# The rotation's sum moved from VectorE to GpSimd, and six more score-maximum tiles run during the projection

**Profiler page.** The page is one execution under the profiler, slowest core; times in us unless marked ns, Lnnn a source line. Parts: engine busy times, 40 slices in busy tenths (PEclk is TensorE's granted clock), DMA queues, the critical chain, the costliest instruction groups (busy, mean ns, idle before and its releaser), DMA issues.

```text
span 896.6 us, 13306 instructions
## 1 busy us (share of the span) xinstructions
PE 823.7 (92%) x4876; PEld 583.2 (65%) x4876; DVE 538.9 (60%) x871; ACT 444.9 (50%) x585; POOL 343.4 (38%) x392
## 2 busy tenths in 40 slices
PE   0799998999989999898899999998989999999998
PEld 0588777877868778533443444432768888888886
DVE  5778888887635787966888888881561111112232
ACT  6877777777515232324778887788221111111110
POOL 5787888879921175610434443222100000000000
PEclk9899999999999999976999999999999999999999
DMA  7334334334447121313101111000202222224555
GB/s 192 129 136 141 141 146 183 141 141 151 167 158 269 38 71 59 101 30 97 37 11 29 37 38 37 3 1 2 94 1 94 94 94 94 97 97 150 200 202 192
DMA packets 38538, 91.85 MB, mean 102 GB/s; under 512 B 12478, under 2 KB 21438, under 8 KB 31308
## 3 DMA queue, kind: packets, MB, share of 16 engines
q1 hardware_dynamic: 38460, 91.01, 29.9%
q10 hardware_dynamic: 16, 0.01, 0.0%
HBM read 62.29 MB, written 28.45 MB: 101 GB/s over the span
## 4 chain that ended last, share of the span: by engine, by line
PE 61%; DVE 17%; issue 7%; ACT 7%; POOL 6%; DMA 1%; SPq 0%; DVEq 0%; POOLq 0%; ACTq 0%
PE ps L1403 8%; PE ps L1404 7%; PE ps L1405 7%; DVE maxima L1234 6%; PE ps L1635 6%; PE ps L1558 5%; PE ps L1423 4%; PE ps L1425 4%; PE ps L1424 4%; PE ps L1617 3%; ACT lines L883 2%; DVE ps L1089 2%; DVE ps L1085 2%; POOL w_scaled L707 2%; ACT probs L1015 1%
## 5 line engine op out<-in xcount | busy, mean ns | idle before, releaser
L1234 DVE TENSOR_REDUCE maxima<-ps 128x1 f32<-128x512 f32 (+3 forms) x320 | 183.1, 629 | 33.4 <-PE ps L1564 24.3
L1015 ACT ACTIVATE probs<-ps,qk_unscale 128x1024 f32<-128x1024 f32 (+1 forms) x192 | 164.7, 897 | 68.3 <-PE ps L1617 66.7
L1403 PE MATMUL ps<-xT_hi,wT 128*128 128x512 f32 x448 | 180.1, 402 | 11.7 <-DVE wT L1097 5.9
L1404 PE MATMUL ps<-xT_hi,wT 128*128 128x512 f32 x448 | 177.1, 395 | 0.0
L1405 PE MATMUL ps<-xT_lo,wT 128*128 128x512 f32 x448 | 176.9, 395 | 0.0
L1105 DVE TENSOR_TENSOR hid<-silu_g,ps 128x512 f32<-128x512 f32 (+1 forms) x56 | 38.3, 684 | 137.9 <-PE ps L1405 137.2
L1558 PE MATMUL ps<-stack_k,stack_q 48*128 48x512 f16 (+3 forms) x384 | 105.9, 343 | 6.7 <-DVE maxima L1234 5.1
L837 POOL TENSOR_SCALAR_AFFINE_SELECT probs<-probs 128x256 f32<-128x256 f32 x128 | 52.2, 408 | 153.4 <-ACT probs L1015 153.3
L1403 PEld LDWEIGHTS ps<-xT_hi,wT 128*128 128x128 f32 x448 | 85.8, 191 | 32.3 <-DVE wT L1097 8.5
L897 ACT ACTIVATE silu_g<-ps 128x512 f32<-128x512 f32 x56 | 33.1, 592 | 136.3 <-PE ps L1405 136.2
L1405 PEld LDWEIGHTS ps<-xT_lo,wT 128*128 128x128 f32 x448 | 85.8, 191 | 18.5
(11 more groups left out here) (138 smaller groups left out, 1374.7 us busy)
## 6 DMA issues: line engine op xcount, KB each, us to landing
wT<-weights_split SPq DMA_DIRECT2D x35, 1024.0 KB, 4.8
weights_split<-wT SPq DMA_DIRECT2D x21, 1024.0 KB, 3.9
codes<-in_L_ffn_gate_q SPq DMA_DIRECT2D x14, 256.0 KB, 2.9
codes<-in_L_ffn_up_q SPq DMA_DIRECT2D x14, 256.0 KB, 3.4
codes<-in_L_ffn_down_q SPq DMA_DIRECT2D x14, 256.0 KB, 3.0
raw_w<-in_L_attn_qkv_w SPq DMA_DIRECT2D x4, 768.0 KB, 6.0
stack_q<-qk_rows SPq DMA_DIRECT2D x42, 64.0 KB
stack_k<-qk_rows SPq DMA_DIRECT2D x42, 64.0 KB
```

The lines of the kernel that those rows point to most:

```text
L1015: act.activation(probs[step % 3][pair][:, :, c:HALF], ps[:, 2 * pair:2 * pair + 2, c:HALF], ACT.Exp, scale=qk_unscale[:, 1:2]).then_inc(ex ...
L1234: dve.tensor_reduce(maxima[:, c // BANK, st, heads[0]:heads[-1] + 1:2], ps[:, side_bank(item), 0:len(heads) * width].rearrange("p (j n) -> ...
L1403: pe.matmul(bank, w[0], xT_hi[:, kt, cols], start=kt == 0, stop=False)
L1404: pe.matmul(bank, w[1], xT_hi[:, kt, cols], start=False, stop=False)
```

**Timings so far.**

| what | value |
|---|---|
| median of 3 runs | 898.16 us (898.11 to 898.61) |
| the profiled execution's own time | 898.36 us |
| its span | 896.6 us |
| PE busy | 823.7 us (92%) |
| DVE busy | 538.9 us (60%) |
| ACT busy | 444.9 us (50%) |
| POOL busy | 343.4 us (38%) |
| granted clock of TensorE, mean | 0.971 |

**Reference program.**

```python
x = x + 0.5 * _L0_ffn_ref(_layernorm(x), ...)
x = x + _L0_attn_ref(_layernorm(x), ...)
x = x + 0.5 * _L0_ffn_ref(_layernorm(x), ...)

def _L0_attn_ref(hidden_states, qkv_w, qkv_b, out_w, out_b):
    qkv = hidden_states @ qkv_w + qkv_b
    q, k, v = jnp.split(qkv, 3, axis=-1)            # each to (b, s, 32, 16)
    q = _rope(q, cos, sin)      # [x1*cos - x2*sin, x2*cos + x1*sin]
    k = _rope(k, cos, sin)
    scores = jnp.einsum('bqhd,bkhd->bhqk', q, k) * scale
    scores = scores + (1.0 - causal) * MASK_VAL
    probs = jax.nn.softmax(scores, axis=-1)
    ctx = jnp.einsum('bhqk,bkhd->bqhd', probs, v).reshape(b, s, e)
    return ctx @ out_w + out_b
```

**Change tried.** The sum of cosine and sine products moves from VectorE's program to GpSimd's, right behind the cosine product of the same unit and ahead of the low half of the unit before. In the plan four tiles, in place of three, follow each of the last five units, and 24 tiles, in place of 18, lie in the projection; 16 stay for the first three steps of the attention.

```diff
         for i in range(5):
-            QKV_PLAN += [("qk", 11 + i)] + leading[3 * i:3 * i + 3]
-        LED = 18
-        QKV_PLAN += [("v", 5), ("max_rows", 0, 0)] + leading[15:17] + [("v", 6)] + leading[17:LED] + [("v", 7)]
+            QKV_PLAN += [("qk", 11 + i)] + leading[4 * i:4 * i + 4]
+        LED = 24
+        QKV_PLAN += [("v", 5), ("max_rows", 0, 0)] + leading[20:22] + [("v", 6)] + leading[22:LED] + [("v", 7)]
...
+            def rope_sum(i):
+
+                pool.wait_ge(cos_done, i + 1)
+                pool.wait_ge(sin_done, i + 1)
+                pool.tensor_tensor(turned[i % 3][:, :], turned[i % 3][:, :], by_cos[i % 2][:, :], ALU.add).then_inc(rope_done, 1)
+
...
             by_cosine(0)
+            rope_sum(0)
             for i in range(1, QK_UNITS):
                 by_cosine(i)
+                rope_sum(i)
                 if i == QK_UNITS - 1:
                     negate_max(0, 0)
                 rope_lo(i - 1)
...
-            def rope_sum(i):
-
-                dve.wait_ge(cos_done, i + 1)
-                dve.wait_ge(sin_done, i + 1)
-                dve.tensor_tensor(turned[i % 3][:, :], turned[i % 3][:, :], by_cos[i % 2][:, :], ALU.add).then_inc(rope_done, 1)
-
...
                 if kind == "qk":
                     i = at_item[0]
                     shuffle(i)
-                    if i > 0:
-                        rope_sum(i - 1)
                     by_sine(i)
-                    if i == QK_UNITS - 1:
-                        rope_sum(i)
```

**Outcome.** Change in run time: +1.1%.

The changed kernel takes 907.38 us, the median of six executions (904.21 to 915.47), against 898.38 us before in the same comparison (897.13 to 899.57). The ratio is 1.0114, with an interval of 1.0092 to 1.0135. The forecast was 894.4 us and faster. The profiled execution took 904.83 us, and its span is 903.1 us, 6.5 us longer than before.

A forecast was written before the change was run, and what follows sets the result against it. DVE was taken to set the pace of the projection's second half and the first attention group. Gains of 0.5 us in the projection and 3.3 at the start of attention sum to 3.8, giving 894.4 us, range 888.8 to 898.0.

The forecast's parts named there:

- beside the first ten units VectorE's room is worth nothing: Projection: of sixteen sums only the last six, 7.9 us, lie where DVE limits; beside the first ten PE runs almost gapless.
- run the six extra tiles in its former gaps: Second half of the projection: PE fits six more maxima tiles into its former gaps, for a gain of 0 to 1 us.
- the 12.4 us that weight loads waited for VectorE: Second half of projection and first attention group: maxima tiles' weight loads wait 12.4 us until DVE has emptied a bank.
- moving the six tiles shortens the start of attention by 3.3 us: First attention group: six maxima of 0.65 us leave, 3.9 us of DVE time, of which 3.3 is counted.
- denser work would keep TensorE at full clock in the first group: Attention after 392 us, left open: full clock would save another 4 to 6 us, ending near 889.
- GpSimd can take the sums: Projection units: a sum of about 1.3 us brings POOL to 3.9 us a unit, against a DVE cadence of about 4.1.
- Its strongest way to a slower kernel: Projection: POOL needs 4.4 us a unit, PE waits some 4 us over eight units, ending at 900; slower by over 0.2%: 0.09.
- 21.0 us off VectorE: Projection: sixteen sums of 1.31 us leave DVE, 21.0 us in all.

**Why the prediction was wrong.**

The main cause of the loss: four maxima tiles stand in a row behind each of five q/k units, there are three PSUM banks for them, and VectorE, in its program's order, shuffles the unit and multiplies it by the sine before it reduces the first tile. TensorE's fourth tile has to wait for that reduction, and the next unit's matmuls stand behind the fourth tile. In the changed kernel TensorE stood 12.7 us in five such waits. With the same instructions, and only the first tile of each four reduced ahead of the shuffle, those waits fell to 1.4 us and the time to 897.38 us (ratio to before 0.9997), against 907.38 with the change as it was.

The unit that VectorE shuffles comes to it from ScalarE's eviction, so the wait of 2.93 us behind the fourth unit spans the end of an eviction, a shuffle, a sine product and the reduction.

Point by point:

- The prediction held that beside the first ten units VectorE's room is worth nothing. Right: TensorE runs up to 350 us almost without a gap in both traces, though GpSimd is busy 9.84 of 10 us.
- It held that TensorE could run the six extra tiles in its former gaps, so that the projection gains 0 to 1 us. This step failed. It counted busy times (3.9 us of GpSimd a unit, a cadence of 4.1 before) and not the order of banks: with three tiles TensorE can write them all and go on to the next unit; with four it cannot. It also took the 12.4 us that weight loads waited for VectorE as TensorE's room, but the matmuls themselves stood only 2.8 us there. The units' cadence, read from TensorE's matmuls, went from 4.4 us to 7.8 (17.62 / 4 and 31.04 / 4), and the last v tile was taken 12.7 us later. The four intervals between the five units grew by 13.4 us. In them TensorE waits 10.2 us for the fourth tile (1.91 + 2.56 + 2.76 + 2.93), where it had stood 1.4 before; 3.9 us go with the half clock, at which some 20 matmuls of two units started every 0.43 us in place of 0.23; the rest, 0.7, is left for the four extra tiles themselves.
- It held that moving the six tiles shortens the start of attention by 3.3 us. The traces bear out that fewer tiles there make it shorter, and rather by more. In the changed kernel the stretch from the last v tile to the first denominators fell by 6.5 us, to 26.2; with the first tile of each four reduced ahead, six tiles fewer as well and a granted clock of 0.64 against 0.59 before, it was 27.6, so 5.2 us less. In the changed kernel the shorter stretch hid half of the 12.7 us by which its projection ended later.
- It left open whether denser work would keep TensorE at full clock in the first group, and gave that 4 to 6 us. In part this came: the granted clock stayed at 1.00 up to about 412 us, where it had fallen at about 392 before, and was at 0.50 for some 13 us in place of 27. Between two kernels with the same instructions a mean clock of 0.74 in place of 0.64 went with 1.4 us (26.2 against 27.6), so an estimate for the step from 0.59 to 0.74 is 2 us. What kept it up is not shown.
- It held that GpSimd can take the sums, since its 3.9 us a unit are just below the old cadence. Nearly right on the size (4.0 us) and incomplete on the consequence. The negation of the first maxima stands on GpSimd behind all of it: with the sum moved alone TensorE came 5 us earlier to the point where it turns them, its matmuls stood 4.5 us there, and the time was 898.41 us, as before (ratio 1.0018, 0.9995 to 1.0040). With that turn one v tile later the projection did end 3.9 us earlier, but the time was still that of before (897.06 us, ratio 1.0000): a wait of 2.8 us for the maxima's rows and a longer time at half clock stood in its place.
- Its strongest way to a slower kernel was that GpSimd needs 4.4 us a unit, that TensorE waits for banks through eight units for some 4 us, and that the kernel ends at 900. TensorE did wait for banks, but for the maxima's and on VectorE, and the price was three times as high. That GpSimd's load was not the cause is shown by the plan of 24 tiles with the sum left on VectorE: 919.5 us (ratio 1.0243), with waits of up to 4.1 us for the fourth tile. So the moved sum made the loss smaller.
- It took 21.0 us off VectorE, to which the six maxima add nothing over the whole kernel. Only 11.4 us of its busy time went. The sine product, which now runs beside GpSimd's cosine product, took 1085 ns in place of 843, 3.9 us in sum, and the products that normalise the rows took 2.5 us more. On offloading, the Trainium skill (Perfetto Trace Analysis, section Optimizing Scalar/DVE Operations) says that GPSIMD and DVE share an SBUF read port and that moving work between the two might not help. The traces agree: the sum itself took VectorE 1.35 us beside GpSimd in most units and 0.69 us where GpSimd ran only a small operation, and it takes GpSimd 1.38.

With 24 tiles, at most three in a row, and TensorE's turn of the first maxima one v tile later, the kernel took 894.19 us (ratio 0.9966). That this lies next to the 894.4 forecast for the change is a coincidence: that plan differs from the change in two places, and only three of the six tiles have left the stretch that the forecast counted on. How its 3.3 us divide between the tiles and a higher clock (0.72 against 0.59) can only be estimated, at about half each.

**What to carry to other kernels.**

Before more tiles are put in a row between two stages, count the buffers against the row: a row that is longer than the number of banks ties the producer to the consumer's place in its program, whatever the busy shares say. If the consumer has other work of the same stage in front, put the reduction that frees the first bank ahead of it. And when work moves to an engine off the critical path, look for the small operation further down its queue that somebody waits for, here a negation of 0.2 us for which TensorE stood 4.5. Taking such a wait away need not pay either: here 3.9 us won at the end of the projection were gone at the end of the kernel.

**What the runs showed of the hardware.**

The unexpected part was how far TensorE's waits carry into its clock. In the changed kernel its matmuls stood 1.9 us at 355 to 357, and the granted clock was 0.66 from 356 to 360 and 0.50, the level of 1.2 GHz, from 360 to 364; a matmul of 512 columns started every 0.43 us there and every 0.23 us at full clock. In the kernel before it had fallen only in attention, at about 392 us. The length of a wait did not decide it: behind the waits of 1.91 and 2.56 us the clock was at 0.50, and behind those of 2.76, 2.93 and 2.59 us that followed it stayed at 1.00. The Trainium skill (TensorE: Matmul & The Clock Gate, section Part 1: The HAM clock gate) says that the gate passes half of the pulses or all by how busy the engine is; by that rule the trace agrees in part, in that the clock fell behind the first two of the five waits and not behind the last three. With the plan of four tiles and the sum on VectorE, where the waits were longest, it was 0.67 to 0.83 from 360 to 400 us.

The same sum of two 128 x 512 tiles on VectorE, next to GpSimd's cosine product and a little later, next to a small GpSimd operation (the kernel before, in time order):

```profile
375.51 1.34 DVE L1217 TENSOR_TENSOR turned<-turned,by_cos 128x512 f32<-128x512 f32 x1
...
377.56 0.69 DVE L1217 TENSOR_TENSOR turned<-turned,by_cos 128x512 f32<-128x512 f32 x1
```

In the other direction GpSimd's small negation took 0.65 us beside VectorE's two-input operations there, and 0.21 us in the changed kernel, where VectorE was reducing out of PSUM.
